# The seam between attention and the second feed-forward block, re-ordered by pairs of tiles, and the last output tiles stored one by one

## The chip, the cores and the metric

One core of one Trainium2 chip runs the whole program. The metric is the device time of one execution in microseconds, lower is better. The kernel was run three times, and one more execution was profiled.

## What is computed

A macaron block on 1,024 tokens (two sequences of 512) of width 512, in float32: half a feed-forward block, latent attention with 32 heads, and the same feed-forward block once more, each behind a layer norm and added to the residual x.

```python
def _layernorm(x, axis=-1, eps=1e-05):
    m = jnp.mean(x, axis=axis, keepdims=True)
    v = jnp.var(x, axis=axis, keepdims=True)
    return (x - m) / jnp.sqrt(v + eps)

x = x + 0.5 * _L0_ffn_ref(_layernorm(x), ...)       # 512 -> 1376 -> 512, silu(gate) * up, low-rank terms
x = x + _L0_attn_ref(_layernorm(x), ...)            # ends in  o @ Wo
x = x + 0.5 * _L0_ffn_ref(_layernorm(x), ...)       # the same weights again
return x
```

## The kernel before

The residual `xres` stays on the chip as eight tiles of 128 tokens by 512. Each engine has its own instruction list, written out by hand in Python functions of the same names (`attention`, `chunk`), and the lists meet only in semaphores. So the order of an engine's work is the order in which its function writes it, and an instruction that waits holds up all that stands behind it on its engine. Products in full precision are made of three matmuls of rounded parts (high times high, high times low, low times high).

**Attention.** It walks over 64 units (a head of one sequence each), `for u in STEPS`. In step u the tensor engine (PE) computes the scores of unit u (L878), one output product (L940, six matmuls of 512 columns), and turns the probabilities of unit u-2 (`turn_probs`, L902). The first piece of `turn_probs(u-2)` waits for `s_norm`, the last instruction of `normalize(u-2)` on the vector engine (DVE): a reciprocal (L1559) and four multiplications (L1563). DVE's own order in step u is `row_max(u, 0)`, `row_max(u, 1)` (L1552), `add_out` (L1577, which adds a finished output product to a residual tile), `row_max(u, 2)`, `normalize(u-1)`, then the fill work of the step. The scalar engine (ACT) takes the exponentials (L1202) between them, `exponentials(u, 2)` last.

**The seam.** Output products are numbered 0 to 63; product n belongs to tile n % 8. The last eight, 56 to 63, come behind the last step. They alternate between two PSUM banks, 6 and 7 (`q_bank`), so that product n waits until `add_out(n-2)` has emptied its bank. When the tile's last product is added, DVE takes the tile's statistics (L1329). After tiles 0 to 3 it combines them (L1335), forms variance plus epsilon (L1338), GpSimd (POOL) raises that to the power -1/2 (L471), DVE normalizes tiles 0 to 3 into `XN` (L1344), PE turns them (`turn_x`, L599, banks 2, 3, 0, 1), ACT copies the rounded part into `XT` (L1051), and DVE subtracts for the rest (`inputs_lo`, L1349). The first matmul of the second feed-forward block (`chunk(2, 0)`, L656) waits for all four tiles' `XT`. Tiles 4 to 7 are its second chunk, with their statistics taken at the seam and the normalization on POOL.

**The end.** `chunk(2, 1)` ends with `residual` (L1400), four additions on DVE that follow the last down products tile by tile (`s_y[2]` counts them). SyncE (SP) stores tiles 0 to 3 in one transfer after chunk 0 and tiles 4 to 7 in one transfer after chunk 1 (L454), 1,024 KB each.

**Weights.** The block's eleven weight tiles of 1,536 KB come back from DRAM as attention frees the memory (L428), in the order of their use.

Of the kernel before, what the change touches and what calls it, by code (L numbers as in the profile page):

```python
# [9 lines left out]
ALU = mybir.AluOpType  # L10
# [72 lines left out]
A_RING = 3  # L83
OUT_AT = 10
RING_USES = {"turn": (), "absorb": ("ab",), "wvo": ("wvo",), "queries": ("q0", "q1"), "values": ()}
RING_EARLY = 9
# [27 lines left out]
def prog(nc, x_in, Wq_a, q_ln, pair_q, Wkv_a, kv_ln, pair_v, ffn_w, lora_p, lora_j, rope_tok, rope_t, mask_in,  # L114
         w_scratch, out):
    with ExitStack() as ctx:
# [205 lines left out]
        def q_bank_free(pe, *use):  # L322
# [6 lines left out]
            pe.wait_ge(done, per_use * i + count)  # L329

        def score_bank(u, n):
            m = 3 * u + n
            return bank[2 + m % 2] if m < 3 * (EARLY - 1) else bank[n]
# [19 lines left out]
        def _(sp):  # L353
# [97 lines left out]
            o = out.rearrange("(t p) d -> p t d", p=P)  # L451
            for c in range(NC):
                sp.wait_ge(s_y[2], CT * (c + 2))
                sp.dma_start(o[:, CT * c:CT * (c + 1)], xres[:, CT * c:CT * (c + 1), :]).then_inc(s_out, 16)  # L454
            sp.wait_ge(s_out, 16 * NC)

        @block.gpsimd
        def _(pool):
# [7 lines left out]

            def ln_rstd(n, c):

                pool.wait_ge(s_stats[n], c + 1)
                half = slice(c * CT, (c + 1) * CT)  # L470
                nc.gpsimd.tensor_tensor(rstd[:, half], rstd[:, half], nhalf[:, 0:CT], ALU.pow).then_inc(s_rstd[n], 1)  # L471
                pool.wait_ge(s_rstd[n], c + 1)

# [3 lines left out]

            def second_half(n):
                ln_rstd(n, 1)

                pool.wait_ge(s_xt[n], CT)
                for t in range(CT):
                    normalized(n, CT + t, XN[:, t, :])

            def first_chunk():
                pool.wait_ge(s_ident, 2)
                pool.wait_ge(s_lphi, 1)
                c = slice(0, 2 * D)
                nc.gpsimd.tensor_tensor(LP[A_LOW, c], LPraw[A_LOW, c], LP[A_LOW, c].bitcast(F32),
                                        ALU.subtract).then_inc(s_lpa, 1)  # L490
                pool.wait_ge(s_lpa, 1)
                ln_rstd(0, 0)
# [4 lines left out]
                second_half(0)  # L497

# [7 lines left out]
            def attention():  # L506
# [47 lines left out]

                ln_rstd(1, 0)
                pool.wait_ge(s_delta, 3 * HT)
# [12 lines left out]

                ln_rstd(1, 1)  # L570
                for t in (CT + 2, CT + 3):
# [14 lines left out]
            attention()  # L586
            ln_rstd(2, 0)
            second_half(2)

        @block.tensor  # L590
        def _(pe):
# [336 lines left out]
            def out_product(n):  # L928

                g, t = n // TT, n % TT  # L930
                if t == 0:
                    pe.wait_ge(s_wvolo, PAIRS * (g + 1))
                if t % QT4 == 0:

                    pe.wait_ge(s_otlo, 5 if n == QT4 else 2 * PAIRS * (g + 1) - 1 + t // QT4)
                q_bank_free(pe, "out", n)
                o = q_bank("out", n)
                for p in range(PAIRS):
                    for a, w in ((0, 0), (0, 1), (1, 0)):
# [50 lines left out]
            def attention():  # L990
# [57 lines left out]
        def _(act):  # L1048
# [267 lines left out]
            chunk(2, 0, False)  # L1316
            chunk(2, 1, True)

        @block.vector
        def _(dve):  # L1320
# [9 lines left out]

            def half_stats(m, first):

                dve.wait_ge(s_st6, TT * m + first + CT)
                for t in range(CT):
                    ins = nc.vector.bn_aggr(mv[:, first + t, :], stat6[:, first + t, :])  # L1335
                link(ins)
                half = slice(first, first + CT)
                nc.vector.tensor_scalar(rstd[:, half], mv[:, half, 1], LN_EPS, None, ALU.add).then_inc(s_stats[m], 1)  # L1338

            def normalize_tiles(n, tiles):  # L1340

                dve.wait_ge(s_rstd[n], 1)
                for t in range(tiles):
                    nc.vector.tensor_scalar(XN[:, t, :], xres[:, t, :], mv[:, t, 0:1], rstd[:, t:t + 1],  # L1344
                                            ALU.subtract, ALU.mult).then_inc(s_xn[n], 1)

# [56 lines left out]
            def first_chunk():  # L1403
# [7 lines left out]
                half_stats(0, 0)  # L1411
                dve.wait_ge(s_lphi, 1)
# [6 lines left out]
                                               ALU.mult).then_inc(s_shift, 1)  # L1419
                normalize_tiles(0, CT // 2)  # L1420
                weight_full(0)
# [8 lines left out]
                for j in range(HT):  # L1430
                    first, second, third = deltas_after(j)
                    if j == 0:
                        for d in first:
                            weight_full(d)
                        for d in first:
                            weight_lo(d)
                        hidden(0, 0, 0)
                        weight_full(5)
                        lora_lo(3)
                        weight_full(6)  # L1440
                        weight_full(7)
# [12 lines left out]
                    for d in second + third:  # L1454
                        weight_lo(d)
                    if j == 2:
                        dve.wait_ge(s_x[CT], 16)
                    if 2 <= j < 2 + CT:
                        tile_stats(CT + j - 2)
                    if j == 2 + CT:  # L1460
                        half_stats(0, CT)
# [5 lines left out]
                half_stats(1, 0)  # L1467

# [105 lines left out]
            def add_out(n):  # L1574
                t = n % TT
                dve.wait_ge(s_op, n + 1)
                nc.vector.tensor_tensor(xres[:, t, :], q_bank("out", n)[:], xres[:, t, :],  # L1577
                                        ALU.add).then_inc(s_xadd, 1)

            def second_chunk():  # L1580
# [39 lines left out]
                half_stats(1, CT)  # L1620

            def attention():
# [46 lines left out]
                values_lo(N_PB - 1)  # L1669
                done = (GROUPS - 1) * TT  # L1670
                for n in range(out_of(STEPS[-1]) + 1, GROUPS * TT):
                    t = n - done
                    if t == TT - 1:
                        inputs_lo(2, 0)
                    add_out(n)
                    if t >= 1:
                        dve.wait_ge(s_xadd, n)
                        tile_stats(t - 1)
                    if t == CT:
                        half_stats(2, 0)  # L1680
                    if t == CT + 1:
                        normalize_tiles(2, CT)
# [7 lines left out]
            nc.vector.memset(free_mark[:], 0.0).then_inc(s_y[2], CT)  # L1690
            chunk(2, 0, False)
# [76 lines left out]
```

## Time and profile before

| | us |
|---|---|
| median of three runs | 916.93 (916.77 to 917.14) |
| the profiled execution, its own time | 916.82 |
| its span (first to last record) | 915.1 |
| PE busy in the span | 880.8 (96%) |
| DVE, ACT, POOL busy | 549.9, 475.2, 242.7 |
| PE idle between 684 and 729 | two short waits in attention, two at the seam |

The span is what the rows below refer to; 1.7 us lie around it. Matmuls are pipelined: one of 512 columns lasts 0.39 in the record while the next starts 0.23 after it, so the end of the last one in a run is not the moment at which the next could have started.

### The profile page before, as it was taken

The numbers are of one execution on the slowest core, as the hardware profiler recorded it, in microseconds if no ns is written. First come the engines' busy times: TensorE is split into PE (matmuls) and PEld (weight loads), VectorE is DVE, ScalarE is ACT, GpSimd is POOL, SyncE is SP. The second block draws the span as 40 slices with busy tenths as digits, with TensorE's granted clock in tenths as the row PEclk, the third lists the DMA queues.
The fourth block names the chain that finished last, engine by engine and source line by source line (L and its number), as shares of the span: only waits on it lengthen the run. The fifth ranks groups of instructions, "written<-read, shape, count | busy, mean of one in ns | idle before, by whom it ended". The sixth has DMA issues, their size and how long they took to land.

```text
span 915.1 us, 13345 instructions
## 1 busy us (share of the span) xinstructions
PE 880.8 (96%) x4791; PEld 710.2 (78%) x4791; DVE 549.9 (60%) x1510; ACT 475.2 (52%) x1188; POOL 242.7 (27%) x286
## 2 busy tenths in 40 slices
PE   8999999999966999999999999999998899999997
PEld 8788888788754777878778787777876688888886
DVE  7877464445665777777777777777776722232222
ACT  4333223336566888787888778888875200010000
POOL 3003022150414345343443435443340130000000
PEclk9999999999998999999999999999999999999999
DMA  9964311100201110011101111010025910000001
GB/s 308 369 272 203 138 34 42 55 1 1 72 1 46 47 47 22 26 47 47 47 4 44 48 47 47 1 47 27 27 76 210 422 52 1 1 25 21 1 1 46
DMA packets 17313, 68.02 MB, mean 74 GB/s; under 512 B 2080, under 2 KB 3760, under 8 KB 14432
## 3 DMA queue, kind: packets, MB, share of 16 engines
q1 hardware_dynamic: 17120, 66.81, 19.8%
q8 instruction: 38, 0.62, 0.3%
q10 hardware_dynamic: 128, 0.37, 0.2%
q14 instruction: 27, 0.22, 0.1%
HBM read 47.77 MB, written 19.40 MB: 73 GB/s over the span
## 4 chain that ended last, share of the span: by engine, by line
PE 89%; ACT 4%; DVE 4%; issue 1%; DMA 1%; POOL 1%; SPq 0%; ACTq 0%; DVEq 0%; POOLq 0%
PE bank L656 26%; PE bank L679 13%; PE bank L878 12%; PE bank L940 10%; PE bank L923 7%; PE bank L902 7%; PE bank L823 2%; PE bank L844 1%; PE bank L843 1%; PE bank L846 1%; PE bank L845 1%; PE bank L847 1%; PE bank L812 1%; PE bank L722 1%; ACT PR L1202 1%
## 5 line engine op out<-in xcount | busy, mean ns | idle before, releaser
L656 PE MATMUL bank<-XT,W 128*128 128x512 f32 x1056 | 251.2, 391 | 2.1 <-DVE XT L1349 1.5
L656 PEld LDWEIGHTS bank<-XT,W 128*128 128x128 f32 x1056 | 196.6, 188 | 42.9 <-DVE XT L1349 2.0
L1202 ACT ACTIVATE PR<-PR,low 128x512 f32<-128x512 f32 (+3 forms) x256 | 142.8, 559 | 63.9 <-DVE low L1552 63.5
L548 POOL TENSOR_TENSOR QF<-QF,SB 64x512 f32<-64x512 f32 x64 | 82.0, 1281 | 243.9 <-DVE SB L1541 241.4
L1552 DVE CUSTOM_DVE_ANT_0 PR<-bank,mask 128x512 f32<-128x512 f32 (+3 forms) x256 | 115.7, 486 | 20.0 <-PE bank L878 17.3
L1077 ACT ACTIVATE S<-bank 128x512 f32<-128x512 f32 x44 | 26.4, 599 | 194.9 <-PE bank L656 194.9
L1387 DVE TENSOR_TENSOR H<-bank,S 128x512 f32<-128x512 f32 x44 | 30.4, 690 | 153.3 <-PE bank L656 153.3
L679 PE MATMUL bank<-W,HH 128*128 128x512 f32 x352 | 109.7, 393 | 1.1 <-issue 1.1
L902 PE MATMUL bank<-ident,PR 128*128 128x128 f32 x640 | 102.0, 275 | 8.9 <-DVE PR L1563 5.8
L1210 ACT COPY PT<-bank 128x512 f32<-128x512 f32 (+1 forms) x192 | 93.1, 512 | 24.3 <-PE bank L902 23.4
L940 PE MATMUL bank<-WVO,OT 128*128 128x512 f32 x384 | 102.0, 403 | 1.0 <-DVE QF L1539 1.0
L902 PEld LDWEIGHTS bank<-ident,PR 128*128 128x128 f32 x640 | 78.6, 141 | 26.8 <-DVE PR L1563 7.3
L552 POOL TENSOR_TENSOR QL<-QF,QH 128x512 fp32r<-128x512 f32 x64 | 81.3, 1292 | 52.0 <-ACT QH L1195 51.8
L1563 DVE TENSOR_SCALAR PR<-PR,recip 128x128 f32<-128x128 f32 (+3 forms) x256 | 87.2, 402 | 2.3
L1189 ACT COPY SB<-bank 32x512 f32<-32x512 f32 x128 | 74.1, 579 | 16.7 <-PE bank L847 15.1
L940 PEld LDWEIGHTS bank<-WVO,OT 128*128 128x128 f32 x384 | 67.8, 189 | 14.1 <-issue 1.5
L923 PE MATMUL bank<-PT,CV 128*64 128x128 f32 (+3 forms) x512 | 75.2, 436 | 0.0
L679 PEld LDWEIGHTS bank<-W,HH 128*128 128x128 f32 x352 | 64.7, 188 | 13.6 <-issue 1.2
L1539 DVE TENSOR_TENSOR QF<-bank,tables 128x512 f32<-128x512 f32 x64 | 44.3, 692 | 47.9 <-ACT SB L1189 47.8
L679 PE MATMUL bank<-W,HL 128*128 128x512 f32 x176 | 68.6, 390 | 0.0
L878 PE MATMUL bank<-KTb,QH 128*128 128x512 f32 (+3 forms) x256 | 67.6, 346 | 1.0 <-DVE low L1552 1.0
L878 PE MATMUL bank<-KTa,QH 128*128 128x512 f32 (+3 forms) x256 | 65.7, 338 | 0.0
(149 smaller groups left out, 1240.7 us busy)
## 6 DMA issues: line engine op xcount, KB each, us to landing
w_scratch<-W SPq DMA_DIRECT2D x11, 1536.0 KB, 5.2
W<-w_scratch SPq DMA_DIRECT2D x11, 1536.0 KB, 10.0
PV<-in_pair_v SPq DMA_DIRECT2D x16, 576.0 KB, 3.9
WF<-in_ffn_w SPq DMA_DIRECT2D x10, 768.0 KB, 12.4
PQ<-in_pair_q SPq DMA_DIRECT2D x16, 448.0 KB, 4.8
out<-xres SPq DMA_DIRECT2D x2, 1024.0 KB, 4.2
xres<-in_x SPq DMA_DIRECT2D x4, 256.0 KB, 5.3
xres<-in_x SPq DMA_DIRECT2D x1, 1024.0 KB, 15.1
```

The source lines that it names most:

```text
L548: nc.gpsimd.tensor_tensor(QF[r, h, :], QF[r, h, :], SB2[r, :], ALU.add).then_inc(s_qadd, 1)
L552: nc.gpsimd.tensor_tensor(QL[pb % 2][:, h, :], QF[:, h, :], QH[pb % 2][:, h, :].bitcast(F32), ALU.subtract).then_inc(s_qlo, 1)
L656: mm = pe.matmul(b[:], W[slot(j, n)][:, 2 * i + w, k * P:(k + 1) * P], XT[:, x, k, :], start=((k, w, x) == order[0]), stop=((k, w, x) == o ...
L679: mm = pe.matmul(bank[4 + t][:], h[:, j % 2, t * P:(t + 1) * P], W[slot(j, n)][:, w, :], start=(j == 0 and h is HH and w == 4), stop=(j == ...
L878: mm = pe.matmul(s[:, o:o + N], x[pb % 2][:, h, qs], k[:, w, 0:N], start=(o == 0 and x is QH and w == 0), stop=(x is QL), skip_group_check ...
L902: mm = pe.matmul(bank[3 + m % 2][:, o:o + P], PR[u % 4][:, i:i + P], ident[:], start=(k == blocks[0] and q == k), stop=True, is_transpose= ...
L923: mm = pe.matmul(bank[5][64 * h:64 * h + 64, k * P:SEQ], CV[:, 4 * b + k, :], PT[(2 * pb + h) % 3][:, i:i + N], start=(k == 0), stop=(k == 2),
L940: mm = pe.matmul(o[:], OT[:, g % 2, t, a, p, :], WVO[:, w, g % 2 * PAIRS + p, :], start=(p == 0 and a == 0 and w == 0), stop=(p == PAIRS - ...
L1202: nc.scalar.activation(PR[u % 4][:, i:i + N], PR[u % 4][:, i:i + N], ACT.Exp, bias=low[:, u % 4, q:q + 1], scale=-1.0, accum_out=sums[:, u ...
L1210: nc.scalar.copy(PT[u % 3][:, i:i + N], bank[3 + m % 2][:, 0:N]).then_inc(s_pt, 1)
L1552: ins = nc.vector.tensor_tensor_reduce(PR[u % 4][:, i:i + N], score_bank(u, n)[:, o:o + N], mask[:, SEQ - N:SEQ], -1.0, LARGEST, ALU.add, ...
L1563: ins = nc.vector.tensor_scalar(PR[u % 4][:, i:i + N], PR[u % 4][:, i:i + N], recip[:, u % 4, q:q + 1], None, ALU.mult)
```

## The change

Four things are edited.

1. **Seam by pairs.** DVE adds products 56 and 57, each with its statistics directly behind it, and combines the two tiles; then the same for 58 and 59 (`some_stats` with a first tile and a count in place of `half_stats`). POOL raises the pairs to the power separately. DVE then normalizes tiles 0 and 1, adds product 60, normalizes tiles 2 and 3, takes `inputs_lo`, and only then adds products 61 to 63 and takes the statistics of tiles 4 to 7. PE turns tiles 0 and 1 ahead of product 62 and tiles 2 and 3 ahead of product 63.
2. **Four banks.** Products 60 and 61 go to banks 4 and 5, which `turn_probs` and `values` have left (`out_bank`), 62 and 63 to banks 6 and 7 as before, each waiting for `add_out` of four products earlier.
3. **Three normalizations sooner.** In steps 61, 63 and 64 DVE runs `normalize(u-1)` ahead of `add_out` and `row_max(u, 2)`.
4. **Last tiles one by one.** Tiles 4 and 6 are stored by SP, tiles 5 and 7 by ACT, each when its own addition is done.

POOL's own wait behind the power operation is now written out by the callers, and the first block leaves it out. The cut diff:

```diff
+OUT_LAST = GROUPS * TT - CT
+        def out_bank(n):
+            return bank[n - OUT_LAST + 4] if OUT_LAST <= n < OUT_LAST + 2 else q_bank("out", n)
...
-            for c in range(NC):
-                sp.wait_ge(s_y[2], CT * (c + 2))
-                sp.dma_start(o[:, CT * c:CT * (c + 1)], xres[:, CT * c:CT * (c + 1), :]).then_inc(s_out, 16)
-            sp.wait_ge(s_out, 16 * NC)
+            sp.wait_ge(s_y[2], CT * 2)
+            sp.dma_start(o[:, 0:CT], xres[:, 0:CT, :]).then_inc(s_out, 16)
+            for t in (CT, CT + 2):
+                sp.wait_ge(s_y[2], CT + t + 1)
+                sp.dma_start(o[:, t, :], xres[:, t, :]).then_inc(s_out, 16)
+            sp.wait_ge(s_out, 16 * (CT + 1))
...
-            ln_rstd(2, 0)
-            second_half(2)
+            some_rstd(2, 1, 0, 2)
+            some_rstd(2, 2, 2, 2)
+            second_half(2, 3)
...
-                q_bank_free(pe, "out", n)
-                o = q_bank("out", n)
+                if n == OUT_LAST:
+                    pe.wait_ge(s_pt, 3 * UNITS)
+                elif n == OUT_LAST + 1:
+                    pe.wait_ge(s_otlo, N_PB)
+                elif n > OUT_LAST + 1:
+                    pe.wait_ge(s_xadd, n - 3)
+                else:
+                    q_bank_free(pe, "out", n)
+                o = out_bank(n)
...
-                for n in range(out_of(STEPS[-1]) + 1, GROUPS * TT):
-                    if n == GROUPS * TT - 1:
-                        for i in range(CT):
-                            turn_x(2, 0, i)
+                for n in range(out_of(STEPS[-1]) + 1, OUT_LAST + 2):
                     out_product(n)
+                turn_x(2, 0, 0)
+                turn_x(2, 0, 1)
+                out_product(OUT_LAST + 2)
+                turn_x(2, 0, 2)
+                turn_x(2, 0, 3)
+                out_product(OUT_LAST + 3)
...
+            for t in (CT + 1, CT + 3):
+                act.wait_ge(s_y[2], CT + t + 1)
+                act.dma_start(out.rearrange("(t p) d -> p t d", p=P)[:, t, :], xres[:, t, :]).then_inc(s_out, 16)
...
+                    if u in (UNITS - 3, UNITS - 1, UNITS):
+                        normalize(u - 1)
                     if out_of(u) is not None:
                         add_out(out_of(u))
                     if u < UNITS:
                         row_max(u, 2)
-                    if u <= UNITS:
+                    if u < UNITS and u not in (UNITS - 3, UNITS - 1):
                         normalize(u - 1)
...
+                for i in range(2):
+                    for t in (2 * i, 2 * i + 1):
+                        n = OUT_LAST - CT + t
+                        add_out(n)
+                        dve.wait_ge(s_xadd, n + 1)
+                        tile_stats(t)
+                    some_stats(2, 2 * i, 2)
+                for t in range(CT):
+                    if t == 2:
+                        add_out(OUT_LAST)
+                    normalized_tile(2, 1 + t // 2, t)
+                inputs_lo(2, 0)
+                for n in range(OUT_LAST + 1, GROUPS * TT):
                     add_out(n)
+                nc.vector.memset(free_mark[:], 0.0).then_inc(s_y[2], CT)
                 dve.wait_ge(s_xadd, GROUPS * TT)
-                tile_stats(TT - 1)
-                half_stats(2, CT)
+                for t in range(CT, TT):
+                    tile_stats(t)
+                some_stats(2, CT, CT)
```

What this does to PE's list at the seam, from product 60 on. Before (`WVO` and `OT` are the operands of an output product, `XN` the normalized tiles, `W9` the first weight tile of the feed-forward block):

```order
L940 MATMUL bank6<-WVO,OT 128x512 x6
L940 MATMUL bank7<-WVO,OT 128x512 x6
L940 MATMUL bank6<-WVO,OT 128x512 x6
L599 MATMUL bank2<-ident,XN 128x128 x4
L599 MATMUL bank3<-ident,XN 128x128 x4
L599 MATMUL bank0<-ident,XN 128x128 x4
L599 MATMUL bank1<-ident,XN 128x128 x4
L940 MATMUL bank7<-WVO,OT 128x512 x6
L656 MATMUL bank0<-XT,W9 128x512 x12
```

And PE's list now:

```order
L960 MATMUL bank4<-WVO,OT 128x512 x6
L960 MATMUL bank5<-WVO,OT 128x512 x6
L609 MATMUL bank2<-ident,XN 128x128 x4
L609 MATMUL bank3<-ident,XN 128x128 x4
L960 MATMUL bank6<-WVO,OT 128x512 x6
L609 MATMUL bank0<-ident,XN 128x128 x4
L609 MATMUL bank1<-ident,XN 128x128 x4
L960 MATMUL bank7<-WVO,OT 128x512 x6
L666 MATMUL bank0<-XT,W9 128x512 x12
```

Product 62 moved from ahead of the four tiles to between the two pairs, so that two products now stand behind the first turned tile.

DVE's list at the seam, from the last addition of tile 2 to the first addition of tile 6 before:

```order
L1577 TENSOR_TENSOR xres<-bank6,xres 128x512
L1329 BN_STATS stat6<-xres 128x6
L1335 BN_AGGR mv<-stat6 128x2 x4
L1338 TENSOR_SCALAR rstd<-mv 128x4
L1577 TENSOR_TENSOR xres<-bank7,xres 128x512
L1329 BN_STATS stat6<-xres 128x6
L1344 TENSOR_SCALAR XN<-xres,mv,rstd 128x512 x4
L1577 TENSOR_TENSOR xres<-bank6,xres 128x512
L1329 BN_STATS stat6<-xres 128x6
L1349 TENSOR_TENSOR XT<-bank2,XT 128x4x128
```

DVE's list now, from the statistics of the second pair on:

```order
L1361 BN_AGGR mv<-stat6 128x2 x2
L1364 TENSOR_SCALAR rstd<-mv 128x2
L1368 TENSOR_SCALAR XN<-xres,mv,rstd 128x512 x2
L1602 TENSOR_TENSOR xres<-bank4,xres 128x512
L1368 TENSOR_SCALAR XN<-xres,mv,rstd 128x512 x2
L1373 TENSOR_TENSOR XT<-bank2,XT 128x4x128
L1373 TENSOR_TENSOR XT<-bank3,XT 128x4x128
L1373 TENSOR_TENSOR XT<-bank0,XT 128x4x128
L1373 TENSOR_TENSOR XT<-bank1,XT 128x4x128
L1602 TENSOR_TENSOR xres<-bank5,xres 128x512
```

The additions of products 61, 62 and 63 moved behind `inputs_lo`, and nothing but product 60's addition stands between the last statistics of the first four tiles and `XT`.

DVE's list in step 63 now, where the normalization of unit 62 (`PR2`) stands between the second and the third row maximum (`PR3`) and ahead of the addition; before, it stood behind `row_max(63, 2)`:

```order
L1577 ISA PR3,low<-bank1,mask 128x128
L1577 ISA low 128x1
L1584 RECIPROCAL recip<-sums 128x4
L1588 TENSOR_SCALAR PR2<-PR2,recip 128x128
L1588 TENSOR_SCALAR PR2<-PR2,recip 128x256
L1588 TENSOR_SCALAR PR2<-PR2,recip 128x384
L1588 TENSOR_SCALAR PR2<-PR2,recip 128x512
L1602 TENSOR_TENSOR xres<-bank6,xres 128x512
L1577 ISA PR3,low<-bank2,mask 128x256
```

## Rows read from the trace of the kernel before

**Rows 1.** Timeline of PE: start, duration, line, operation, count, [idle before, releaser].

```profile
687.68 0.40 PE L878 MATMUL bank<-KTb,QL 128*128 128x512 f32 x1
689.09 0.66 PE L902 MATMUL bank<-ident,PR 128*128 128x128 f32 x4 [1.01 <-DVE PR L1563]
...
699.55 0.38 PE L902 MATMUL bank<-ident,PR 128*128 128x128 f32 x2
701.64 0.65 PE L902 MATMUL bank<-ident,PR 128*128 128x128 f32 x4 [1.71 <-DVE PR L1563]
...
712.35 9.83 PE L940 MATMUL bank<-WVO,OT 128*128 128x512 f32 x42
723.16 2.03 PE L599 MATMUL bank<-ident,XN 128*128 128x128 f32 x16 [0.98 <-DVE XN L1344]
724.95 1.63 PE L940 MATMUL bank<-WVO,OT 128*128 128x512 f32 x6
728.12 11.18 PE L656 MATMUL bank<-XT,W 128*128 128x512 f32 x48 [1.53 <-DVE XT L1349]
```

**Rows 2.** Timeline of DVE in steps 61 and 63.

```profile
685.46 0.28 DVE L1552 CUSTOM_DVE_ANT_0 PR<-bank,mask 128x128 f32<-128x128 f32 x1
...
687.55 0.17 DVE L1559 RECIPROCAL recip<-sums 128x4 f32<-128x4 f32 x1
...
697.99 0.29 DVE L1552 CUSTOM_DVE_ANT_0 PR<-bank,mask 128x128 f32<-128x128 f32 x1
...
700.31 1.27 DVE L1563 TENSOR_SCALAR PR<-PR,recip 128x128 f32<-128x128 f32 x4
```

**Rows 3.** Timeline of ACT, the exponentials of `exponentials(62, 2)`, and the copies into `XT`.

```profile
693.32 0.51 ACT L1202 ACTIVATE PR<-PR,low 128x256 f32<-128x256 f32 x1
...
723.86 2.06 ACT L1051 CAST XT<-bank 128x512 fp32r<-128x512 f32 x4 [10.80 <-PE bank L599]
```

**Rows 4.** Timeline of DVE at the seam.

```profile
714.04 0.69 DVE L1577 TENSOR_TENSOR xres<-bank,xres 128x512 f32<-128x512 f32 x1 [0.26 <-PE bank L940]
...
720.11 0.68 DVE L1329 BATCH_NORM_STATS2 stat<-xres 128x6 f32<-128x512 f32 x1
720.83 0.38 DVE L1335 BATCH_NORM_AGGREGATE mv<-stat 128x2 f32<-128x6 f32 x4
721.24 0.17 DVE L1338 TENSOR_SCALAR rstd<-mv 128x4 f32<-128x4 f32 x1
...
722.56 1.92 DVE L1344 TENSOR_SCALAR XN<-xres,mv,rstd 128x512 f32<-128x512 f32 x4
...
725.59 2.47 DVE L1349 TENSOR_TENSOR XT<-bank,XT 128x512 fp32r<-128x512 f32 x4
...
733.96 0.69 DVE L1387 TENSOR_TENSOR H<-bank,S 128x512 f32<-128x512 f32 x1 [3.49 <-PE bank L656]
```

**Rows 5.** Timeline of POOL at the seam.

```profile
721.49 1.03 POOL L471 TENSOR_TENSOR rstd<-rstd,nhalf 128x4 f32<-128x4 f32 x1 [36.85 <-DVE rstd L1338]
```

**Rows 6.** Timeline of DVE at the end of the program.

```profile
907.73 2.73 DVE L1400 SCALAR_TENSOR_TENSOR xres<-bank,xres 128x512 f32<-128x512 f32 x4 [1.38 <-PE bank L679]
```

**Rows 7.** Timeline of SP at the end of the program.

```profile
910.49 0.39 SPq L454 DMA_DIRECT2D out<-xres  x1
```

**Rows 8.** DMA issues by line: engine, count, KB each, median us from issue to landing.

```profile
out<-xres SPq DMA_DIRECT2D x2, 1024.0 KB, 4.2
...
WAraw<-in_Wkv_a SPq DMA_DIRECT2D x1, 256.0 KB, 3.9
tok_table<-in_rope_tok SPq DMA_DIRECT2D x1, 128.0 KB, 2.1
```

**Rows 9.** Stretches: PE, PEld, DVE, ACT, POOL busy, granted clock, DMA share, GB/s.

```profile
680.00:690.00 10.00, 8.99 (x58) 6.39 (x55) 7.26 (x24) 7.55 (x22) 3.02 (x3) 1.00 0.80 313
...
725.00:730.00 5.00, 3.46 (x16) 2.56 (x15) 4.96 (x11) 2.19 (x3) 0.00 (x0) 1.00 1.00 428
```

**Rows 10.** The same view, a stretch of 10 us where attention begins.

```profile
290.00:300.00 10.00, 7.38 (x30) 6.53 (x31) 6.65 (x26) 8.04 (x24) 6.64 (x11) 0.66 0.00 0
```

More of the change, by code:

```diff
@@ L465, in _, with some_rstd @@
                                     pattern=[[-1, P]], channel_multiplier=1).then_inc(s_ident, 1)
[L467 to L472, printed above, removed]
+            def some_rstd(n, number, first, count):
+                pool.wait_ge(s_stats[n], number)
+                some = slice(first, first + count)
+                nc.gpsimd.tensor_tensor(rstd[:, some], rstd[:, some], nhalf[:, 0:count],
+                                        ALU.pow).then_inc(s_rstd[n], 1)
             def normalized(n, t, dst):
@@ L476, in normalized, with second_half @@
                                         ALU.subtract, ALU.mult).then_inc(s_xn[n], 1)
-            def second_half(n):
-                ln_rstd(n, 1)
+            def second_half(n, number):
+                some_rstd(n, number, CT, CT)
+                pool.wait_ge(s_rstd[n], number)
                 pool.wait_ge(s_xt[n], CT)
@@ L491, in first_chunk @@
                 pool.wait_ge(s_lpa, 1)
-                ln_rstd(0, 0)
+                some_rstd(0, 1, 0, CT)
                 for i in range(3):
@@ L496, in first_chunk @@
                                             W[slot(0)][:, 2 * i, :].bitcast(F32), ALU.subtract).then_inc(s_wlo0, 1)
-                second_half(0)
+                second_half(0, 2)
             def rms(t):
@@ L553, in rotate @@
                                                 ALU.subtract).then_inc(s_qlo, 1)
-                ln_rstd(1, 0)
+                some_rstd(1, 1, 0, CT)
+                pool.wait_ge(s_rstd[1], 1)
                 pool.wait_ge(s_delta, 3 * HT)
@@ L568, in attention @@
                 rotate(2)
-                ln_rstd(1, 1)
+                some_rstd(1, 2, CT, CT)
+                pool.wait_ge(s_rstd[1], 2)
                 for t in (CT + 2, CT + 3):
@@ L1329, in tile_stats, with some_stats, normalized_tile @@
                 nc.vector.bn_stats(stat6[:, t, :], xres[:, t, :]).then_inc(s_st6, 1)
[L1331 to L1335, printed above, removed]
+            def some_stats(m, first, count):
+                dve.wait_ge(s_st6, TT * m + first + count)
+                for t in range(first, first + count):
+                    ins = nc.vector.bn_aggr(mv[:, t, :], stat6[:, t, :])
                 link(ins)
[L1337 to L1345, printed above, removed]
+                some = slice(first, first + count)
+                nc.vector.tensor_scalar(rstd[:, some], mv[:, some, 1], LN_EPS, None, ALU.add).then_inc(s_stats[m], 1)
+            def normalized_tile(n, count, t):
+                dve.wait_ge(s_rstd[n], count)
+                nc.vector.tensor_scalar(XN[:, t, :], xres[:, t, :], mv[:, t, 0:1], rstd[:, t:t + 1],
+                                        ALU.subtract, ALU.mult).then_inc(s_xn[n], 1)
             def input_lo(n, c, t):
@@ L1410, in first_chunk @@
                     tile_stats(t)
-                half_stats(0, 0)
+                some_stats(0, 0, CT)
                 dve.wait_ge(s_lphi, 1)
@@ L1419, in first_chunk @@
                                                ALU.mult).then_inc(s_shift, 1)
-                normalize_tiles(0, CT // 2)
+                for t in range(CT // 2):
+                    normalized_tile(0, 1, t)
                 weight_full(0)
@@ L1460, in first_chunk @@
                     if j == 2 + CT:
-                        half_stats(0, CT)
+                        some_stats(0, CT, CT)
                 inputs_lo(0, 1)
@@ L1466, in first_chunk @@
                     tile_stats(t)
-                half_stats(1, 0)
+                some_stats(1, 0, CT)
             def latent_inputs_lo(t):
@@ L1576, in add_out @@
                 dve.wait_ge(s_op, n + 1)
[L1577 removed]
+                nc.vector.tensor_tensor(xres[:, t, :], out_bank(n)[:], xres[:, t, :],
                                         ALU.add).then_inc(s_xadd, 1)
@@ L1619, in second_chunk @@
                     tile_stats(t)
-                half_stats(1, CT)
+                some_stats(1, CT, CT)
             def attention():
@@ L1669, in attention @@
                 values_lo(N_PB - 1)
[L1670 to L1674, printed above, removed]
-                    add_out(n)
[L1676 to L1682, printed above, removed]
+                for i in range(2):
[11 more added lines that the diff above has]
+                for n in range(OUT_LAST + 1, GROUPS * TT):
+                    add_out(n)
+                nc.vector.memset(free_mark[:], 0.0).then_inc(s_y[2], CT)
                 dve.wait_ge(s_xadd, GROUPS * TT)
-                tile_stats(TT - 1)
-                half_stats(2, CT)
+                for t in range(CT, TT):
+                    tile_stats(t)
+                some_stats(2, CT, CT)
             first_chunk()
@@ L1689, in _ @@
             attention()
-            nc.vector.memset(free_mark[:], 0.0).then_inc(s_y[2], CT)
             chunk(2, 0, False)
```

## The prediction

> **What bounds the kernel now.** I read the page first: PE is busy for 96% of the span, so only its idle stretches can be won, and behind its last matmul the path to the end of the program. Then the timeline of PE between 684 and 745, where the reader is to look for the bracket that names an idle stretch and its releaser. There are four. Two are in attention, before the first piece of `turn_probs(60)` at 689.09 and of `turn_probs(62)` at 701.64, both released by DVE's normalization. Two are at the seam, before the four turned tiles at 723.16 (released by `XN`) and before the feed-forward block at 728.12 (released by `XT`) [rows 1]. The bracket counts from the end of the last record, but PE could have started 0.23 behind the start of a 512-column matmul and 0.11 behind that of a 128-column one: 42 matmuls take (9.83 - 0.39) / 41 = 0.230 each [rows 1]. Measured so, the waits are
>
> - 689.09 - (687.68 + 0.23) = 1.18
> - 701.64 - (699.55 + 2 x 0.11) = 1.87
> - 723.16 - (712.35 + 42 x 0.23) = 1.15
> - 728.12 - (724.95 + 6 x 0.23) = 1.79
>
> together 5.99 [rows 1]. The rest of the path is PE at work, up to the last down product, then DVE's last additions, the store issued at 910.49, and its landing [rows 6, 7, 8].
>
> **Normalizations sooner.** In step 61 DVE's reciprocal started at 687.55 and PE at 689.09, 1.54 later [rows 1, 2]. Now it starts where `row_max(61, 1)` ends, 685.46 + 0.28 = 685.74 [rows 2], which frees PE at 687.28, ahead of the 687.91 at which it arrives. In step 63 the same sum is 697.99 + 0.29 + 1.54 = 699.82 against 699.77 [rows 1, 2]: 0.05 of the wait stays. Its inputs are ready, since the exponential of unit 62 that comes last began at 693.32 [rows 3]. Won: 1.18 + 1.87 - 0.05 = 3.0. What pays is `row_max(u, 2)` and the addition, late by one normalization; the next that wants them is the exponential, and behind it the next step's normalization. In step 64 that one is due only when PE has done an output product, `value_weights` and `values`, which is why no wait stands there before, and moving it there wins nothing.
>
> **The seam.** Times here are the trace's, moved by the 3.0. Product 56 begins at 709.35, its addition 1.69 later (714.04 - 712.35 [rows 1, 4]) at 711.04, and product n follows every 1.38. An operation of DVE that needs its predecessor's result starts 0.72 behind it (720.11 to 720.83 [rows 4]), another 0.61 to 0.69. So: addition 57 at 712.4, statistics 713.2, combination 713.9 (four took 0.41 with their successor [rows 4], two about 0.25), variance 714.1, addition 58 at 714.3, addition 59 at 715.7, combination 717.1, variance 717.4, normalization of tile 0 at 717.5. PE can turn it 0.60 behind that start (722.56 to 723.16 [rows 1, 4]), at about 718.0; with the smaller spacings at 717.8. It is through with product 61 at 709.35 + 6 x 1.38 = 717.6. A wait of 0.2 to 0.5 is left in place of the 1.15; I take 0.4.
>
> Turning a tile takes PE 0.45 ((724.95 - 723.16) / 4 [rows 1]). Product 62 runs from 718.9 to 720.3, tiles 2 and 3 are turned by 721.2, product 63 ends at 722.6. Tiles 2 and 3 are normalized by 719.9, well before. ACT's copy starts 0.70 behind a turn (723.16 to 723.86) and takes about 0.5 [rows 1, 3], so the last one starts at 721.5 and ends at 722.1; DVE's subtraction needs about 0.65 [rows 4]. The block starts at 722.8, 0.2 late, in place of the 1.79. The seam wins (1.15 - 0.4) + (1.79 - 0.2) = 2.3. Its four banks cost nothing and are what lets DVE leave products 61 to 63 alone: with two banks product 62 would wait for addition 60.
>
> POOL's power of a pair is not in the trace; four columns take 1.03 [rows 5], and between zero and that the second pair's is done by 718.6, ahead of tile 2's normalization, which has 0.8 to spare before PE wants it. So it is free at either end. Queued behind `inputs_lo` on DVE are now three additions and four statistics with their combination, some 4.9 from 722.7 to 727.6. `hidden(2, 0, 0)` wants DVE 5.84 behind the block's start (733.96 - 728.12 [rows 1, 4]), at 728.6. Cover shrinks from 3.5 to 1.0 and holds. Weights: 313 GB/s over the 10 us from 680 are 3.1 MB, the first two tiles of 1,536 KB; nine are left, and at the 428 GB/s of the full DMA engines one takes 3.7 [rows 9], less than the 8.2 that the block spends on one (36 matmuls of 0.23), so these hide too.
>
> **The end.** DVE's four additions are 0.68 apart and end at 910.46 [rows 6]. Before, all four tiles left then: issued 910.49, landed 4.2 later [rows 7, 8]. Now only 256 KB leave at that time, by ACT's queue. No store of this size is in the trace. Nearest are 128 KB in 2.1 and 256 KB in 3.9, the latter issued right behind another load; a line from 128 KB in 2.1 to 1,024 KB in 4.2 [rows 8] gives 2.4. I take 2.4, because the tile ahead is issued 0.68 earlier and little can queue: won 1.8, with 0.3 and 2.1 as ends.
>
> The Trainium skill, "DMA: Bandwidth & Descriptors", section on the anatomy of one DMA, fits a transfer as about 2.0 us fixed plus bytes over 436 GB/s; by that fit, an estimate, 256 KB take 2.6 and 1.6 would be won. By the other page rule there, at least 1 MiB per DMA (Rules for kernel authors), the split speaks against itself; the 4.2 of the whole megabyte is longer than a small transfer's time, and what counts here is the last tile alone.
>
> Two edits more cost nothing: the wait that the first block's POOL drops stands before a wait for ACT, and the moved `memset` is 0.06 long on DVE.
>
> **Sum.** 3.0 + 2.3 + 1.8 = 7.1. The span of 915.1 becomes 908.0; the profiled execution's own time, 916.82, is 0.11 below the median of 916.93, so on the median I forecast 909.8.
>
> **Rivals.**
> (a) *DVE becomes the bound of the seam.* Adding and taking statistics of the same tile is a chain of 1.33 to 1.41 per product against PE's 1.38; with semaphore delays on each link PE waits 1 or more at the first turned tile, and every later step with it. For it: the slack at that point is negative already. Against: the spacings are the trace's. It gives 911.0.
> (b) *The store wins little*, 0.3: 911.3. The 3.9 row speaks for it, the emptiness of the queues at the end against.
> (c) *The normalizations do not free PE*, because the exponential behind the late `row_max` takes over: 3.0 comes back, 912.8. Against: nothing of unit u-1 hangs on the moved pieces of step u.
> (d) *Small transfers pay one after another.* Four of 2.4 from the first addition's end, 908.41, end at 918.0 instead of 914.7, 3.3 later: 909.8 + 1.8 + 3.3 = 914.9. This is what the 1 MiB rule of the Trainium skill ("DMA: Bandwidth & Descriptors", Rules for kernel authors) would lead one to fear.
> (e) *The change does not reach the path at all*: 916.9.
> (f) *Slower: the clock.* In the 10 us from 290 the granted clock was 0.66, with PE busy for 7.38 of them [rows 10]: part of them ran at 1.2 GHz. If the new rhythm of products and turned tiles let it fall, each us at that level loses half a us of work. It decides from a loss of 7.1 + 1.8 = 8.9, that is about 18 us at 1.2 GHz: 918.8 and more. Against: at the seam the clock stayed 1.00 even with PE busy 3.46 of 5 [rows 9], and now it idles less.
>
> **How the numbers follow.** Forecast, 908.9 to 910.6: 64%. (a) 13%, (b) 8%, (c) 5%, (d) 3%, (e) 3%, (f) 3%, still faster than 908.9 1%. The forecast with (a) and (b) makes 85%, trimmed at 911.4; the lower end is the seam with no wait left (0.6) and the store at 2.1 (0.3). A measurement of this kernel can tell about 0.2%, 1.8 us, from no change. Faster: all but (e) and (f), 94%; same 3%; slower 3%.
>
> **What the profile after would show.** PE's timeline without a wait in steps 62 and 64, with one of 0.2 to 0.5 before the first turned tile and one of about 0.2 before the feed-forward block, which starts near 722.8. `hidden(2, 0, 0)` idle before it for PE, not late. A last store of 256 KB that lands 2.4 after the issue. I am wrong if a wait reappears before `turn_probs` in steps 62 to 65, if the first turned tile waits over 1, or if the end behind the last addition is over 4.

## The result, and the profile after

| | before | after |
|---|---|---|
| median, runs | 916.85 us (916.56 to 917.14, 4 runs) | 910.16 us (909.72 to 910.53, 4 runs) |
| profiled execution, its span | 915.1 us | 908.5 us |

The ratio is 0.9927, with a 95% interval of 0.9916 to 0.9939: 6.7 us faster, where 7.1 were forecast (909.8, range 908.9 to 911.4).

The timeline of PE in the kernel after, over the places of [rows 1] (start, duration, line, operation, count, [idle before, releaser]):

```profile
687.63 0.71 PE L888 MATMUL bank<-KTb,QH 128*128 128x512 f32 x2
688.17 0.39 PE L888 MATMUL bank<-KTb,QL 128*128 128x512 f32 x1
688.40 0.60 PE L912 MATMUL bank<-ident,PR 128*128 128x128 f32 x4
...
698.02 0.60 PE L912 MATMUL bank<-ident,PR 128*128 128x128 f32 x4
...
698.82 0.38 PE L912 MATMUL bank<-ident,PR 128*128 128x128 f32 x2
699.39 0.63 PE L912 MATMUL bank<-ident,PR 128*128 128x128 f32 x4 [0.19 <-ACT PT L1233]
...
710.08 8.48 PE L960 MATMUL bank<-WVO,OT 128*128 128x512 f32 x36
718.69 1.11 PE L609 MATMUL bank<-ident,XN 128*128 128x128 f32 x8
719.55 1.63 PE L960 MATMUL bank<-WVO,OT 128*128 128x512 f32 x6
721.02 1.04 PE L609 MATMUL bank<-ident,XN 128*128 128x128 f32 x8
721.81 1.63 PE L960 MATMUL bank<-WVO,OT 128*128 128x512 f32 x6
723.62 11.22 PE L666 MATMUL bank<-XT,W 128*128 128x512 f32 x48 [0.18 <-DVE XT L1373]
```

Against [rows 1]: the wait of step 62 is gone (688.17 + 0.23 = 688.40). Of that of step 64, 0.35 is left (699.39 - 698.82 - 0.22), and another engine releases it, ACT. Ahead of the first turned tile 0.33 is left (718.69 - 710.08 - 36 x 0.23), ahead of the feed-forward block 0.43 (723.62 - 721.81 - 1.38). The count of 1.38 for a product is a little short where the product stands alone between turned tiles: product 62 has no wait behind it, and the next turned tile starts 721.02 - 719.55 = 1.47 after it. Measured by that, the block waits 0.34 here, and waited 1.70, not 1.79, before; the gain is the same.

DVE at the seam in the kernel after, to be held against [rows 4]:

```profile
715.68 0.69 DVE L1355 BATCH_NORM_STATS2 stat<-xres 128x6 f32<-128x512 f32 x1
716.29 0.68 DVE L1602 TENSOR_TENSOR xres<-bank,xres 128x512 f32<-128x512 f32 x1
717.00 0.69 DVE L1355 BATCH_NORM_STATS2 stat<-xres 128x6 f32<-128x512 f32 x1
717.73 0.25 DVE L1361 BATCH_NORM_AGGREGATE mv<-stat 128x2 f32<-128x6 f32 x2
718.01 0.17 DVE L1364 TENSOR_SCALAR rstd<-mv 128x2 f32<-128x2 f32 x1
718.09 1.00 DVE L1368 TENSOR_SCALAR XN<-xres,mv,rstd 128x512 f32<-128x512 f32 x2
719.00 0.68 DVE L1602 TENSOR_TENSOR xres<-bank,xres 128x512 f32<-128x512 f32 x1
719.61 0.99 DVE L1368 TENSOR_SCALAR XN<-xres,mv,rstd 128x512 f32<-128x512 f32 x2
720.51 1.28 DVE L1373 TENSOR_TENSOR XT<-bank,XT 128x512 fp32r<-128x512 f32 x2
722.27 1.29 DVE L1373 TENSOR_TENSOR XT<-bank,XT 128x512 fp32r<-128x512 f32 x2 [0.48 <-ACT XT L1074]
...
729.50 0.69 DVE L1411 TENSOR_TENSOR H<-bank,S 128x512 f32<-128x512 f32 x1 [1.02 <-PE bank L666]
```

From 715.68 to 721.79 DVE has no idle time: before the first turned tile it is what PE waits for, 718.09 to 718.69 being the same 0.60 as in the kernel before. The last row shows the cover behind it, 1.02 in place of the 3.49 of [rows 4].

ACT at the seam, and POOL, in the kernel after:

```profile
721.65 1.07 ACT L1074 CAST XT<-bank 128x512 fp32r<-128x512 f32 x2 [1.20 <-PE bank L609]
```

```profile
715.13 0.72 POOL L477 TENSOR_TENSOR rstd<-rstd,nhalf 128x2 f32<-128x2 f32 x1 [30.03 <-DVE rstd L1364]
718.26 0.92 POOL L477 TENSOR_TENSOR rstd<-rstd,nhalf 128x2 f32<-128x2 f32 x1 [2.41 <-DVE rstd L1364]
```

POOL's second power ends at 719.18, 0.43 before DVE normalizes tile 2, and costs nothing.

The end of the kernel after, DVE's last additions, then the issues of out by engine with KB and us to landing:

```profile
903.27 2.73 DVE L1424 SCALAR_TENSOR_TENSOR xres<-bank,xres 128x512 f32<-128x512 f32 x4 [1.38 <-PE bank L689]
```

```profile
out<-xres SPq DMA_DIRECT2D x2, 256.0 KB, 2.1
out<-xres ACTq DMA_DIRECT2D x2, 256.0 KB, 2.1
```

A tile lands in 2.1, where the four together took 4.2 [rows 8]. From DVE's last addition to the end of the span it was 915.1 - 910.46 = 4.64, and is 908.5 - 906.00 = 2.50: 2.14 won.

**A measure free of what lies ahead.** The first matmul of `scores(62, 0)` starts at 687.14 before and at 687.63 after, although every engine's list is the same up to step 61 but for POOL's dropped wait in the first block (and one wait on DVE there, written twice). That wait does not explain it: over the profiles that lack it the same point lies between 686.5 and 688.7, on both sides of the kernel before. From there to the start of the feed-forward block is a stretch that repeats: three kernels with the same lists there (the change and two of the runs below, one store and all stores by SP) gave 35.99, 35.99 and 36.00. It is 728.12 - 687.14 = 40.98 before, 723.62 - 687.63 = 35.99 after. From the block's start to DVE's last additions it is 179.61 and 179.65. So the profiled execution adds up as 4.99 + 2.14 - 0.49 - 0.04 = 6.6, the difference of the spans. Below, "the stretch" is the one from those scores to the block.

### The profile page after: what moved, and what is told of

Its sections match the earlier page's. It is cut to its first block, busy times and chain, and to the rows that moved or that the text cites. A ratio compares the mean times of both kernels' runs of the same rounds, so it can differ in the third digit from the quotient of the medians.

```text
span 908.5 us, 13348 instructions
## 1 busy us (share of the span) xinstructions
PE 882.2 (97%) x4791; PEld 711.5 (78%) x4791; DVE 550.7 (61%) x1511; ACT 474.7 (52%) x1188; POOL 243.1 (27%) x287
## 4 chain that ended last, share of the span: by engine, by line
PE 90%; ACT 4%; DVE 3%; issue 1%; DMA 1%; POOL 1%; SPq 0%; ACTq 0%; DVEq 0%; POOLq 0%
PE bank L666 26%; PE bank L689 13%; PE bank L888 13%; PE bank L960 9%; PE bank L933 7%; PE bank L912 7%; PE bank L833 2%; PE bank L854 1%; PE bank L856 1%; PE bank L855 1%; PE bank L853 1%; PE bank L857 1%; PE bank L822 1%; PE bank L732 1%; ACT PR L1225 1%
```

## Experiments

### The normalizations back

```diff
-                    if u in (UNITS - 3, UNITS - 1, UNITS):
-                        normalize(u - 1)
...
-                    if u < UNITS and u not in (UNITS - 3, UNITS - 1):
+                    if u <= UNITS:
                         normalize(u - 1)
```

> The changed kernel with the three normalizations back behind row_max(u, 2); seam, banks and store stay as changed. Theory: PE again waits about 1.2 us ahead of turn_probs(60) and 1.9 ahead of turn_probs(62), in place of 0 and 0.35, so the median goes from 910.2 to 912.9 (2.7 us slower). Rival: what frees PE in step 64 is ACT's copy of turned probabilities and not DVE, so that only step 62's wait comes back: 911.4.

Measured: 912.92 us (912.77 to 913.32), ratio to the kernel before 0.9957 [0.9945, 0.9970]. The stretch is 726.15 - 687.42 = 38.73, 2.74 more than with the change. Both waits are back, as in [rows 1] (timeline of PE):

```profile
689.38 0.66 PE L912 MATMUL bank<-ident,PR 128*128 128x128 f32 x4 [1.01 <-DVE PR L1588]
...
701.90 0.66 PE L912 MATMUL bank<-ident,PR 128*128 128x128 f32 x4 [1.71 <-DVE PR L1588]
```

The theory holds (912.9 expected) and its rival falls (911.4): the three normalizations are worth 2.7.

### One store

The last four tiles by one transfer of SP, none by ACT:

```diff
-            sp.wait_ge(s_y[2], CT * 2)
-            sp.dma_start(o[:, 0:CT], xres[:, 0:CT, :]).then_inc(s_out, 16)
-            for t in (CT, CT + 2):
-                sp.wait_ge(s_y[2], CT + t + 1)
-                sp.dma_start(o[:, t, :], xres[:, t, :]).then_inc(s_out, 16)
...
+            for c in range(NC):
+                sp.wait_ge(s_y[2], CT * (c + 2))
+                sp.dma_start(o[:, CT * c:CT * (c + 1)], xres[:, CT * c:CT * (c + 1), :]).then_inc(s_out, 16)
...
-            for t in (CT + 1, CT + 3):
-                act.wait_ge(s_y[2], CT + t + 1)
-                act.dma_start(out.rearrange("(t p) d -> p t d", p=P)[:, t, :], xres[:, t, :]).then_inc(s_out, 16)
```

> The changed kernel with the last four tiles stored in one transfer by SP, as before. Theory: the end behind DVE's last addition grows from 2.5 us to 4.6, so 912.3 (2.1 us slower), and nothing else moves. Rival: half of what the profile showed there was chance between two profiled executions, 911.2.

Measured: 912.35 us (911.53 to 912.73), 0.9949 [0.9936, 0.9963]. The stretch is 723.08 - 687.09 = 35.99, to the hundredth that of the change, and the end behind DVE's last addition is 910.1 - (902.70 + 2.73) = 4.67. The stores are worth 4.67 - 2.50 = 2.2, and the stretch shows that they touch nothing ahead of the block.

### The old seam

The kernel before, with the normalizations and the stores of the change (cut: of each the lines that come first); so its seam alone is old.

```diff
+                    if u in (UNITS - 3, UNITS - 1, UNITS):
+                        normalize(u - 1)
...
+            for t in (CT, CT + 2):
+                sp.wait_ge(s_y[2], CT + t + 1)
+                sp.dma_start(o[:, t, :], xres[:, t, :]).then_inc(s_out, 16)
```

> The kernel before with the three normalizations sooner and the last tiles stored one by one, the seam itself as before. Theory: PE waits 1.1 us ahead of the four turned tiles and 1.8 ahead of the feed-forward block, in place of 0.33 and 0.43, so 912.4 (2.2 us slower than the changed kernel). Rival: the seam's waits have shrunk already by what DVE got ahead in steps 61 to 64, so that the new order wins under 1 us: 911.0.

Measured: 912.68 us (911.90 to 913.27), 0.9953 [0.9940, 0.9965]. The stretch is 725.51 - 687.30 = 38.21, 2.22 more than with the change. The waits of the seam are those of [rows 1] (timeline of PE):

```profile
720.57 2.03 PE L601 MATMUL bank<-ident,XN 128*128 128x128 f32 x16 [0.98 <-DVE XN L1349]
...
725.51 4.83 PE L658 MATMUL bank<-XT,W 128*128 128x512 f32 x20 [1.55 <-DVE XT L1354]
```

What DVE got ahead in steps 61 to 64 did not shrink them, since the seam is paced by PE's products. With the first run, 2.74 + 2.22 = 4.96 of the 4.99: the parts add up, and none gives back what another wins. Counted from the kernel before it is the same: the normalizations alone win 40.98 - 38.21 = 2.77, the seam alone 40.98 - 38.73 = 2.25.

### Two banks, in the changed order

```diff
-            return bank[n - OUT_LAST + 4] if OUT_LAST <= n < OUT_LAST + 2 else q_bank("out", n)
+            return q_bank("out", n)
...
-                elif n > OUT_LAST + 1:
-                    pe.wait_ge(s_xadd, n - 3)
-                else:
-                    q_bank_free(pe, "out", n)
+                q_bank_free(pe, "out", n)
```

> The changed kernel with its last products on banks 6 and 7 only, each product waiting for the addition of two products earlier. Theory: product 63 waits for addition 61, which stands behind the four subtractions on DVE and ends at about 724.1 in the changed kernel's times; it starts at 724.2 in place of 721.8, and the block starts 2.0 us later: 912.2. Rival: DVE has slack enough that only product 62 waits 0.2 us for addition 60: 910.4.

Measured: 913.32 us (912.34 to 913.44), 0.9959 [0.9947, 0.9972]. The stretch is 726.70 - 688.40 = 38.30, 2.31 more. The wait stands where the theory put it, ahead of product 63, and has taken the block's with it. It is somewhat longer than expected: the theory had the block 2.0 later and the time at 912.2. The rest of the excess lies ahead of the stretch, which starts at 688.40 in this profile and at 687.63 with the change. PE's timeline:

```profile
725.21 1.66 PE L950 MATMUL bank<-WVO,OT 128*128 128x512 f32 x6 [2.16 <-DVE xres L1592]
726.70 11.06 PE L666 MATMUL bank<-XT,W 128*128 128x512 f32 x48
```

### Two banks, addition 61 ahead of the subtractions

To tell whether the number of banks costs, or the place of one addition, the edit of the last run with this one more:

```diff
+                add_out(OUT_LAST + 1)
                 inputs_lo(2, 0)
-                for n in range(OUT_LAST + 1, GROUPS * TT):
+                for n in range(OUT_LAST + 2, GROUPS * TT):
                     add_out(n)
```

> The changed kernel on banks 6 and 7 only for its last products, with addition 61 moved on DVE ahead of the four subtractions. From the start of unit 62's scores to the start of the feed-forward block the changed kernel takes 35.99 us, and 38.30 with two banks and its own order. Theory: the two banks hurt only through the place of addition 61; now product 62 waits 0.2 for addition 60 and nothing else is late, so 36.2 in that stretch, 910.4 in all. Rival: two banks cost by themselves, because product 63 still waits for addition 61, 37 or more in that stretch, 911.2 or more.

Measured: 910.01 us (909.37 to 910.97), 0.9928 [0.9913, 0.9943]. The stretch is 722.72 - 686.50 = 36.22, 0.23 more than with the change, and the theory (36.2) holds against its rival (37 or more). What is left is product 62's wait for addition 60: it starts 718.62 - 717.56 = 1.06 behind the first turned tile, where it starts 0.86 behind it with four banks (719.55 - 718.69). PE's timeline with two:

```profile
717.56 1.11 PE L609 MATMUL bank<-ident,XN 128*128 128x128 f32 x8
718.62 1.66 PE L950 MATMUL bank<-WVO,OT 128*128 128x512 f32 x6
```

So four banks save 0.2 in that order and 2.3 in the changed one. What they buy is the freedom to leave additions 61 to 63 for later, and it is hardly needed.

### Step 64: normalization back, product first

Two edits, one each:

```diff
-                    if u in (UNITS - 3, UNITS - 1, UNITS):
+                    if u in (UNITS - 3, UNITS - 1):
                         normalize(u - 1)
...
-                    if u < UNITS and u not in (UNITS - 3, UNITS - 1):
+                    if u <= UNITS and u not in (UNITS - 3, UNITS - 1):
                         normalize(u - 1)
```

> The changed kernel with the normalization of step 64 back behind the addition, those of steps 61 and 63 sooner. Theory: it is wanted only behind an output product, value_weights and values, so the stretch stays 36.0 and the time 910.2. Rival: the late exponential of unit 63 makes it due, and PE waits 0.3 or more ahead of turn_probs(63): 36.3 in that stretch.

Measured: 909.80 us (909.37 to 910.23), 0.9925 [0.9910, 0.9939], and a stretch of 722.69 - 686.68 = 36.01. The third of the three normalizations wins nothing, as the prediction had it.

```diff
-                        if n == 1 and out_of(u) is not None:
+                        if n == (0 if u == UNITS else 1) and out_of(u) is not None:
                             out_product(out_of(u))
```

> The changed kernel with one more edit: in step 64 PE computes output product 54 ahead of the first turned piece of unit 62, where it stood behind it. Theory: the 0.35 us of wait left at that place (released by ACT's copy of the piece of unit 61 turned just before, since two banks alternate there) goes under the product's 1.38 us, so 0.3 faster: 909.8. Rival: the wait is DVE's normalization of unit 62 or moves to the next turned piece, and nothing is won: 910.2.

Measured: 910.63 us (909.30 to 911.38), 0.9926 [0.9913, 0.9938]; the stretch is 724.77 - 688.69 = 36.08. Here the rival is right that nothing is won. The wait of 0.35 is gone from the first turned piece, and another stands ahead of the third (timeline of PE):

```profile
700.02 1.62 PE L960 MATMUL bank<-WVO,OT 128*128 128x512 f32 x6
701.48 1.03 PE L912 MATMUL bank<-ident,PR 128*128 128x128 f32 x8
702.76 0.44 PE L912 MATMUL bank<-ident,PR 128*128 128x128 f32 x2 [0.24 <-ACT PT L1233]
```

Turned pieces alternate between two banks, and each waits for ACT to have copied the one two before. In the last steps there are no scores between them; moved work covers one such wait and uncovers the next.

### The two waits that the seam has left

First the block's alone: the tiles are turned into banks 0 to 3 in order, and the block's first matmuls take the high parts first, so that DVE's last subtractions are waited for only before the matmuls that read them.

```diff
+            if n == 2 and c == 0:
+                return bank[t]
             return bank[(2 + t) % 4]
...
-                if n == 0 and c == 0 and j == 0:
+                if c == 0 and j == 0:
                     order = [(k, w, x) for w, x in ((0, 0), (1, 0), (0, 1)) for k in range(KD)]
...
+                    if n == 2 and c == 0 and j == 0 and i == 0 and k == 0 and x == 1:
+                        pe.wait_ge(s_xlo[2], CT)
...
-                pe.wait_ge(s_xlo[n], (c + 1) * CT)
+                if c == 0:
+                    pe.wait_ge(s_xhi[n], CT)
+                    pe.wait_ge(s_xlo[n], 2)
+                else:
+                    pe.wait_ge(s_xlo[n], (c + 1) * CT)
                 gate_up(n, c, 0)
```

> The changed kernel with tiles turned into banks 0 to 3 in order and the block's first matmuls high parts first, turned tiles in pairs as changed. Theory: only the wait of 0.43 ahead of the block goes, that of 0.33 ahead of the first turned tile stays: 35.6 in the stretch, 909.8 in all. Rival: the first matmuls wait again for DVE when the low parts are due, 8 matmuls in: 36.0.

Measured: 909.75 us (909.08 to 910.30), 0.9923 [0.9907, 0.9940]; the stretch is 723.34 - 687.69 = 35.65. The block starts behind product 63 without a wait, 723.34 - 721.87 = 1.47 after it (timeline of PE), which wins 0.34; the first turned tile still waits, 0.33:

```profile
718.75 1.11 PE L611 MATMUL bank<-ident,XN 128*128 128x128 f32 x8
...
721.87 1.63 PE L968 MATMUL bank<-WVO,OT 128*128 128x512 f32 x6
723.34 11.05 PE L670 MATMUL bank<-XT,W 128*128 128x512 f32 x48
```

Then both: also product 62 again ahead of all four turned tiles.

```diff
-                for n in range(out_of(STEPS[-1]) + 1, OUT_LAST + 2):
+                for n in range(out_of(STEPS[-1]) + 1, OUT_LAST + 3):
                     out_product(n)
                 turn_x(2, 0, 0)
                 turn_x(2, 0, 1)
-                out_product(OUT_LAST + 2)
                 turn_x(2, 0, 2)
```

> The changed kernel with product 62 again ahead of the four turned tiles, the tiles turned into banks 0 to 3 in order, and the first matmuls of the feed-forward block in the order high parts first, so that they wait for ACT's four copies and only later for DVE's four subtractions. Theory: PE comes to the first turned tile 1.4 us later and finds it ready, and begins the block without a wait, so both remaining waits (0.33 and 0.43) go: 909.4. Rival: four tiles turned in a row outrun DVE's normalization of tiles 2 and 3 (ready at 720.1 and 720.6 in the changed kernel's times, wanted at 720.6 and 721.1) and ACT's copies (0.5 us each against product 63), so one wait of 0.4 or more comes back: 910.2.

Measured: 908.89 us (907.99 to 909.48), 0.9907 [0.9894, 0.9921]. The stretch is 722.73 - 687.46 = 35.27, 0.72 less than with the change, and PE has no wait at the seam:

```profile
709.91 9.84 PE L968 MATMUL bank<-WVO,OT 128*128 128x512 f32 x42
719.59 1.91 PE L611 MATMUL bank<-ident,XN 128*128 128x128 f32 x16
721.26 1.64 PE L968 MATMUL bank<-WVO,OT 128*128 128x512 f32 x6
722.73 11.04 PE L670 MATMUL bank<-XT,W 128*128 128x512 f32 x48
```

With DVE's new order and the high parts first, the four tiles can be turned in a row: placing product 62 between the pairs is then not needed, and costs the 0.33 ahead of the first. The 0.72 is read from the stretch; the intervals of the two kernels' medians still overlap.

### All of it together

> The edits of the two runs before this one together. Theory: both gains add up, since each is a wait of its own on PE's path: 909.1, that is 1.1 below the changed kernel. Rival: DVE is the bound of the seam, so what PE wins in step 64 it waits at the turned tiles: 909.6.

The edits of the last run and product 54 first in step 64. Measured: 908.67 us (908.49 to 909.15), 0.9908 [0.9893, 0.9923]; the stretch is 722.00 - 686.67 = 35.33. The gains do not add up, since the one of step 64 does not exist, and no wait at the turned tiles took its place either. The median lies below both expectations, but so does that of the run before it, from which it differs by less than can be told; these two are the fastest of this study.

### All stores by SP

```diff
-            for t in (CT, CT + 2):
+            for t in range(CT, TT):
...
-            for t in (CT + 1, CT + 3):
-                act.wait_ge(s_y[2], CT + t + 1)
-                act.dma_start(out.rearrange("(t p) d -> p t d", p=P)[:, t, :], xres[:, t, :]).then_inc(s_out, 16)
```

> The changed kernel with all four last tiles stored by SP one by one, none by ACT. Theory: issuing takes 0.39 us and the tiles are 0.68 apart, so one queue is enough and the time stays within 0.1 us: 910.2. Rival: SP falls behind between its waits, or transfers of one queue wait for each other, and the last tile leaves 0.4 to 1 us late: 910.9.

Measured: 909.79 us (908.97 to 910.75), 0.9919 [0.9905, 0.9932]; the end behind DVE's last addition is 908.1 - (902.84 + 2.73) = 2.53 against 2.50. The second queue wins nothing. SP's four issues fit between the additions (timeline of SP):

```profile
903.56 2.37 SPq L460 DMA_DIRECT2D out<-xres  x4
```

## Why the prediction was right, and where it missed

| term | forecast | profile | the run that isolates it |
|---|---|---|---|
| normalizations | 3.0 | 25.21 - 22.45 = 2.76 (scores of unit 62 to product 56) | 2.74 |
| seam | 2.3 | 15.77 - 13.54 = 2.23 (product 56 to the block) | 2.22 |
| stores | 1.8 | 2.14 | 2.17 |
| sum | 7.1 | 7.13 | 7.13 |

Each term was won at the place that the prediction named, but that the sum agrees to a tenth is luck: the normalizations won 0.24 less than forecast and the stores 0.34 more.

**The bound** was read rightly: four waits of PE, 5.99 together (5.90 with the block's at 1.70), and the tail behind it.

**Normalizations.** The step that missed is "0.05 of the wait stays" in step 64: 0.35 stays. I looked only at the releaser that the row named, DVE, and took its end for the end of the wait. Behind it ACT's copy was hidden, 0.3 later, and the profile after names it. It is a mis-size of 0.3 in 3.0, and by the prediction's own sign, a wait that reappears before `turn_probs` in steps 62 to 65, it is a miss. That the place in step 64 wins nothing was right (36.01 against 35.99).

**The seam.** The wait ahead of the first turned tile was put at 0.4 and is 0.33; DVE's chain of add and statistics is the bound there, as worked out. The step "so the last one starts at 721.5 ... 0.2 late" missed: by its own count the block waits 0.43. Held against the start of product 56, PE is through with product 63 0.14 sooner than forecast (13.11 against 13.25) and the block starts 0.09 later (13.54 against 13.45). The later start is DVE's: I let its last subtraction follow ACT's last copy; but its last two follow the third copy, one behind the other, 722.27 + 1.29 = 723.56. In the seam's sum little of this shows, 2.23 against 2.3.

**The banks.** "Cost nothing and are what lets DVE leave products 61 to 63 alone" holds, but the reason given was half of it: with two banks it is not the 0.2 for addition 60 that hurts, it is product 63 behind addition 61, 2.3 in all; and moving one addition mends it to 0.2.

**The end.** Only the size was off: the line through 128 KB in 2.1 and 1,024 KB in 4.2 gave 2.4, and 256 KB land in 2.1. The Trainium skill ("DMA: Bandwidth & Descriptors", the anatomy of one DMA) states its fit, 2.0 us fixed plus bytes over 436 GB/s, for transfers that GpSimd issues. Carried over to these stores, which SP and ACT issue, it gives an estimate of 2.6 against the row's 2.1; the measurement decides. Rival (d), that small transfers pay one after another, is refuted by 2.50 behind the last addition with four tiles 0.68 apart.

**Covers.** POOL's pair (0.72 and 0.92), `hidden(2, 0, 0)` (cover 1.02, forecast 1.0), and the moved `row_max` held as argued. Rival (a) is true in kind, DVE does bound the seam's first half, but at 0.33 and not at 1. Rivals (b), (c), (e) and (f) did not come. Of (c) the first half is in the trace and harmless: the late exponential holds DVE's reciprocal in step 64 for 0.67, and that normalization is not yet due.

**The total.** Terms of 7.13 and a difference of medians of 6.69 are not the same, and in the profiled executions the rest is above the seam, 0.49 up to the scores of unit 62. Three kernels that differ in nothing that was seen to cost time (the change, step 64 back, all stores by SP) have medians of 910.16, 909.80 and 909.79; their mean is 909.9.

## What to carry to other kernels

Where an engine waits for a chain, write out each link with the two spacings that the trace shows, one for an operation that needs its predecessor and one for one that does not, and then do the same for the next engine that could release the wait: the row names only the last of them, and removing it leaves the second. What one more bank is worth depends on the order of the engine that empties it: 2.3 here in one order of DVE's additions, 0.2 in another. And what leaves the chip behind the last computation is best kept small: here 256 KB in place of 1,024 KB behind the last addition won 2.2.

## What the runs showed of the hardware

The part of the program that no experiment touched takes 686.5 to 688.7 us, up to the scores of unit 62, over thirteen profiles. Part of that is the granted clock: this is the view of stretches (PE, PEld, DVE, ACT, POOL busy, granted clock, DMA share, GB/s) where attention begins, of the kernel after:

```profile
280.00:290.00 10.00, 7.58 (x36) 5.93 (x36) 5.17 (x17) 7.15 (x17) 4.20 (x4) 0.83 0.25 100
290.00:300.00 10.00, 6.89 (x32) 5.90 (x33) 7.37 (x27) 7.51 (x23) 6.83 (x11) 0.83 0.00 0
```

and of the run with product 54 first, whose scores of unit 62 start last of all, at 688.69:

```profile
200.00:300.00 100.00, 84.76 (x440) 68.98 (x440) 57.72 (x198) 59.91 (x160) 30.40 (x38) 0.93 0.08 28
```

In the kernel before the loss lay in the second 10 us alone (1.00, then 0.66 [rows 10]). That is not the change's doing: the changed kernel with one store, its list the same there, also has 1.00 and 0.66. PE runs at 1.2 GHz in part of that stretch; when the clock falls and for how long differs between executions of the same list. The mean over 200 to 300 is 0.97 in the kernel before, and 0.93 and 0.95 in the two profiles whose scores of unit 62 start last, 688.69 and 688.40. It does not order them all: with all stores by SP it is 0.95 and they start at 687.22, with the high parts first it is 0.97 and they start at 687.69. Part of the spread is older than that: the first turned tile of the program starts at 11.75 before and at 12.48 after, and DVE's first statistics, which wait for the loads of `xres`, at 5.38 and 6.07. How much each part gives was not measured. It sets what can be told here: effects under 1 us show in a stretch of the trace and hardly in a median of four or five runs.
